# The mask applied as the bias of the exponential, and pairs of exponentials added on POOL, in a masked cross-attention

**Profile.** One profiled execution on the slowest core, in us unless ns is written; L12 is line 12 of the kernel. 1 busy time (PEld: TensorE's weight loads), 2 busy tenths in 40 slices (PEclk: granted clock), 3 DMA queues, 4 the chain that ended last, 5 costly groups with the idle time before them and its releaser, 6 DMA issues. The chain is left out here.

```text
span 853.4 us, 17077 instructions
## 1 busy us (share of the span) xinstructions
PE 693.9 (81%) x7119; PEld 392.7 (46%) x7119; DVE 451.7 (53%) x665; ACT 421.9 (49%) x543; POOL 14.3 (2%) x34
## 2 busy tenths in 40 slices
PE   2669998997998898638967997689999999815498
PEld 1534454443444333324666764545444444413265
DVE  2439899899989889712336144422214140343144
ACT  1546676666566554105321321378888889502121
POOL 2000000000000000000000000000000000010000
PEclk9889999999999999859996999699999999966599
DMA  4372143334013200066200000453433131000400
GB/s 136 109 173 76 51 112 77 110 77 100 26 51 89 50 2 1 2 164 223 99 1 1 1 0 15 115 125 91 97 100 100 61 89 29 2 17 1 148 0 13
DMA packets 53199, 58.30 MB, mean 68 GB/s; under 512 B 9064, under 2 KB 35584, under 8 KB 52608
## 3 DMA queue, kind: packets, MB, share of 16 engines
q1 hardware_dynamic: 53120, 57.17, 24.5%
HBM read 46.34 MB, written 10.81 MB: 67 GB/s over the span
## 5 line engine op out<-in xcount | busy, mean ns | idle before, releaser
L954 ACT ACTIVATE xa_e_ring<-banks 128x1024 f32<-128x1024 f32 x256 | 260.0, 1022 | 97.2 <-PE banks L769 43.9
L762 PE MATMUL banks<-xa_q_blocks,xa_kstack 128*128 128x512 f16 x512 | 176.0, 385 | 4.6 <-issue 2.6
L1065 DVE TENSOR_TENSOR xa_g_ring<-xa_e_ring,xa_gpT 128x1024 f32<-128x1024 f32 x128 | 155.5, 1215 | 33.9 <-ACT xa_e_ring L954 30.8
L781 PE MATMUL banks<-xa_g_ring,xa_v 128*8 128x128 f32 x2048 | 80.3, 275 | 23.7 <-DVE xa_e_sum L1069 20.0
L769 PE MATMUL banks<-xa_negT,ident_bf 128*128 128x512 bf16 x256 | 98.1, 383 | 0.0
L781 PEld LDWEIGHTS banks<-xa_g_ring,xa_v 128*8 128x8 f32 x2048 | 44.1, 89 | 79.0 <-issue 75.0
L781 PE MATMUL banks<-xa_e_ring,xa_v 128*9 128x128 f32 x2048 | 79.8, 274 | 0.0
L1069 DVE TENSOR_TENSOR xa_e_sum<-xa_e_ring 128x1024 f32<-128x1024 f32 x64 | 77.9, 1217 | 0.0
L762 PEld LDWEIGHTS banks<-xa_q_blocks,xa_kstack 128*128 128x128 f16 x512 | 42.7, 98 | 76.3 <-issue 51.7
L781 PEld LDWEIGHTS banks<-xa_e_ring,xa_v 128*9 128x9 f32 x2048 | 43.3, 90 | 53.5 <-issue 53.4
L1036 DVE SCALAR_TENSOR_TENSOR xa_k<-banks,xa_bk,xa_k 128x512 f16<-128x512 f32 x32 | 24.0, 749 | 75.2 <-ACT xa_k L897 75.0
(11 more groups left out here) (280 smaller groups left out, 841.2 us busy)
## 6 DMA issues: line engine op xcount, KB each, us to landing
xa_kstack<-k_scratch SPq DMA_DIRECT2D x64, 256.0 KB, 5.3
xa_ctx_rows<-in_ctx_dram SPq DMA_DIRECT2D x32, 256.0 KB, 3.2
k_scratch<-xa_k SPq DMA_DIRECT2D x32, 256.0 KB, 2.3
xa_mask_i<-in_mask_BxSxS_ik_dram SPq DMA_DIRECT2D x4, 1024.0 KB, 6.6
xa_gp<-in_fside_BxSxS_dram SPq DMA_DIRECT2D x16, 256.0 KB, 3.9
ret_lam_scratch<-ret_lam SPq DMA_DIRECT2D x4, 512.0 KB, 4.8
ret_lamw<-ret_lam_scratch SPq DMA_DIRECT2D x4, 512.0 KB, 5.2
ffn_w<-in_L_ffn_W_dram SPq DMA_DIRECT2D x1, 1024.0 KB
```

The source lines that it names most:

```text
L762: last = nc.tensor.matmul(bank[r][:], cols(kstack[:, b % 2, r, :], c, P), q_blocks[:, b % 2, r, :, :].rearrange("p j t -> p (j t)"), start ...
L781: last = nc.tensor.matmul(bank[4][32 * j:32 * j + VW, r * P:(r + 1) * P], v[:, b % 2, c, 4 * r + j, :], pv_in[:, k, 4 * rr + j, :], start= ...
L954: nc.scalar.activation(e_ring[:, k, :, :].rearrange("p (r c) t -> p r (c t)", r=2), banks[:, 2 * (k % 2):2 * (k % 2) + 2, :], ACT.Exp).the ...
L1065: last = nc.vector.tensor_tensor(g_ring[:, k, :, :], e_ring[:, k, :, :], bcast(weights, 1, 8), ALU.mult)
```

**Starting point.**

- Time (median of 3): 854.75 us
- The profiled execution's own time: 855.06 us
- Its span: 853.4 us
- PE busy: 693.9 us (81%)
- DVE busy: 451.7 us (53%)
- ACT busy: 421.9 us (49%)
- POOL busy: 14.3 us (2%)
- 75 to 315 us (240 us of the masked units): PE, DVE, ACT, POOL busy: 219.3, 218.0, 149.2, 0 us
- First reduction of the mask's rows (L1014), which the first query tile waits for: 19.01 to 21.30 us

**Task.**

```python
q = split_heads(layernorm(x) @ wq_k + wq_b)          # 4 x 16 x 128 x 8
k = split_heads(ctx_1024 @ wk_k + wk_b)              # 4 x 16 x 2048 x 8
v = split_heads(ctx_1024 @ wv_k + wv_b)
logits = einsum('bhqd,bhkd->bhqk', q, k) / sqrt(8)
logits = logits + ((1.0 - mask) * -1e9)[:, None]     # mask: 4 x 128 x 2048, int32
attn = softmax(logits, -1) * group_prob[:, None]     # fside_BxSxS2_0: 4 x 128 x 2048
x = x + merge_heads(einsum('bhqk,bhkd->bhqd', attn, v)) @ wo_k + wo_b
```

**Change tried.** The mask no longer goes through TensorE. One row of it per batch is loaded (16 rows of 128 keys), turned once by TensorE, and becomes a column of 0 or -1e9 for each chunk, which is the bias of the exponential. Since that holds only where all rows of a batch's mask are alike, the whole mask and a copy of it shifted by one row are loaded later on and compared on VectorE, and the result goes into the check at the end of the layer. The addition of the pairs of exponentials moves from VectorE to POOL, with a semaphore of its own (`pairs_out`). The diff, cut to its core:

```diff
                         def score(b, n, c, hf):
 ...
-                                    stop=not masked)
-                                if masked:
-                                    mask_cols = negT[:, b % 2, c, :] if isinstance(c, int) else negT[
-                                        :, b % 2, bass.ds(c, 1), :].rearrange("p a q -> p (a q)")
-                                    last = nc.tensor.matmul(bank[r][:], ident_bf[:], bcast(mask_cols, 1, 4),
-                                                            start=False, stop=True)
+                                    stop=True)
 ...
                     def _(pool):
 ...
+                        if masked:
+                            for n in range(B * NU):
+                                k = n % 4
+                                if k >= 2:
+                                    pool.wait_ge(exp_out, n + 1 + EXP_AHEAD)
+                                    pool.wait_ge(mixed_out, n - 3 + MIXED_AHEAD)
+                                    nc.gpsimd.tensor_tensor(e_sum[:, k - 2, :, :], e_ring[:, k - 2, :, :],
+                                                            e_ring[:, k, :, :], ALU.add).then_inc(pairs_out, 1)
 ...
+                def pairs_through(n):
+                    return 2 * (n // 4) + n % 4 - 1
 ...
                         def mix(b, n, c, k):
 ...
                             if masked and k >= 2:
+                                pe.wait_ge(pairs_out, pairs_through(n))
 ...
-                        def exponentials(n, k):
+                        def exponentials(n, chunk, k):
                             act.wait_ge(scores_out, n + 1)
                             act.wait_ge(mixed_out, n - 3 + MIXED_AHEAD)
-                            if masked and k < 2 and not (isinstance(n, int) and n < 2):
-                                act.wait_ge(weighted_out, n - 1)
+                            if masked and n >= 4:
+                                act.wait_ge(pairs_out, pairs_through(n - 2 if k < 2 else n - 4))
                             nc.scalar.activation(e_ring[:, k, :, :].rearrange("p (r c) t -> p r (c t)", r=2),
-                                                 banks[:, 2 * (k % 2):2 * (k % 2) + 2, :], ACT.Exp).then_inc(exp_out, 1)
+                                                 banks[:, 2 * (k % 2):2 * (k % 2) + 2, :], ACT.Exp,
+                                                 bias=cols(neg, chunk, 1) if masked else 0.0).then_inc(exp_out, 1)
 ...
                         def weigh(b, n, c, k):
 ...
-                            last = nc.vector.tensor_tensor(g_ring[:, k, :, :], e_ring[:, k, :, :],
-                                                           bcast(weights, 1, 8), ALU.mult)
-                            if k >= 2:
-                                last = nc.vector.tensor_tensor(e_sum[:, k - 2, :, :], e_ring[:, k - 2, :, :],
-                                                               e_ring[:, k, :, :], ALU.add)
-                            last.then_inc(weighted_out, 1)
+                            nc.vector.tensor_tensor(g_ring[:, k, :, :], e_ring[:, k, :, :], bcast(weights, 1, 8),
+                                                    ALU.mult).then_inc(weighted_out, 1)
 ...
-                        def alive_rows(b):
-                            dve.wait_ge(mask_in, 16 * (b + 1))
-                            nc.vector.tensor_reduce(alive[:, b:b + 1], mask_i[:, b % 2, :], AX_X,
-                                                    ALU.max).then_inc(alive_out, 1)
 ...
+                        def compare_rows(b):
+                            dve.wait_ge(mask_in, ROWS_IN * (b // 2 + 1))
+                            nc.vector.tensor_tensor_reduce(
+                                mask_rows[:, b % 2, :], mask_rows[:, b % 2, :], next_rows[:, b % 2, :], 1.0, 0.0,
+                                ALU.subtract, ALU.max, unlike[:, b:b + 1]).then_inc(unlike_out, 1)
```

More of the change, by code:

```diff
@@ L492, in perceiver_kernel @@
                              "q_turned", "q_hi_out", "q_parts_out", "q_blocks_out"))
[L493 to L496, removed]
+        keep_out, keep_turned, unlike_out, sides_turned, gpT_out = (
+            sem(n) for n in ("keep_out", "keep_turned", "unlike_out", "sides_turned", "gpT_out"))
+        scores_out, exp_out, weighted_out, pairs_out, mixed_out, acc_out = (
+            sem(n) for n in ("scores_out", "exp_out", "weighted_out", "pairs_out", "mixed_out", "acc_out"))
         (rings_ready, wo_in, q_rows_turned, den_spread, attended, attended_steps, output_summed, q_bound_out,
@@ L503, in perceiver_kernel @@
         x_steps = [sem("x_steps0"), sem("x_steps1")]
-        N_SAFE = 10
+        N_SAFE = 15
         NW = 6
         def cross_attention(layer, w, masked):
-            RANGE, FP16_RANGE, DEAD_RANGE = 80.0, 1000.0, 32.0
+            ROWS_IN = 2 * 7 * 16
+            RANGE, FP16_RANGE, UNSAFE = 80.0, 1000.0, 1000.0
             SCALE = DH ** -0.5
-            W0 = 16 * NW * layer
+            W_ALL = 16 * (NW + B) + 16 * NW * layer
             with ExitStack() as c2:
@@ L542, in cross_attention @@
                 e_ring = sb("e_ring", [P, 4, 8, P])
-                alive = sb("alive", [P, B])
                 if masked:
                     gp = sb("gp", [P, GK])
-                    mask_i = sb("mask_i", [P, 2, S2], I32)
-                    neg = sb("neg", [P, S2], BF16)
-                    neg_scale, neg_bias = sb("neg_scale", [P, B]), sb("neg_bias", [P, B])
                     gpT = sb("gpT", [P, 2, NCH, P])
-                    negT = sb("negT", [P, 2, NCH, P], BF16)
                     g_ring = sb("g_ring", [P, 4, 8, P])
                     e_sum = sb("e_sum", [P, 2, 8, P])
+                    mask_rows = sb("mask_rows", [P, 2, S2], I32)
+                    next_rows = sb("next_rows", [P, 2, S2], I32)
+                    keep_int = sb("keep_int", [B * NCH, P], I32)
+                    keep_rows = sb("keep_rows", [B * NCH, P])
+                    keep_any = sb("keep_any", [B * NCH, 1])
+                    keep = sb("keep", [P, B * NCH])
+                    neg = sb("neg", [P, B * NCH])
+                    not_binary = sb("not_binary", [P, B * NCH])
+                    unlike = sb("unlike", [P, B + 1])
+                    any_key, no_key = sb("any_key", [1, B]), sb("no_key", [1, 1])
                 num = sb("num", [P, B, 512])
@@ L563, in cross_attention @@
                 last_mixed = lambda b: U0 + (b + 1) * NU + MIXED_AHEAD
-                neg_bank = banks[:, 7, :].bitcast(BF16)[:, 0:GK]
                 HALF_STACK = 16 * 4
@@ L592, in load @@
                     if masked:
-                        sp.dma_start(mask_i[:, 0, :], A["mask_BxSxS2_ik1"][0]).then_inc(mask_in, 16)
+                        for b in range(B):
+                            sp.dma_start(keep_int[b * NCH:(b + 1) * NCH, :],
+                                         A["mask_BxSxS2_ik1"][b, 0].rearrange("(c p) -> c p", p=P)).then_inc(w_in, 16)
                 layer_norm(load)
@@ L633, in _ @@
                                 store_keys(b - 1, 1)
-                            if m == 1 and masked:
-                                sp.wait_ge(mask_in, 16)
-                                sp.dma_start(mask_i[:, 1, :], A["mask_BxSxS2_ik1"][1]).then_inc(mask_in, 16)
+                            if masked and m in (GPB + 1, 2 * GPB + 1):
+                                if m > 2 * GPB:
+                                    sp.wait_ge(unlike_out, 2)
+                                for i in range(2):
+                                    rows = A["mask_BxSxS2_ik1"][2 * (m // GPB - 1) + i]
+                                    sp.dma_start(mask_rows[:, i, :], rows).then_inc(mask_in, 16)
+                                    for p0, p1 in ((0, 112), (112, 120), (120, 124), (124, 126), (126, 127)):
+                                        sp.dma_start(next_rows[p0:p1, i, :], rows[p0 + 1:p1 + 1]).then_inc(mask_in, 16)
+                                    sp.dma_start(next_rows[P - 1:P, i, :], rows[0:1]).then_inc(mask_in, 16)
                             if m == 0:
@@ L647, in _ @@
                                 if m:
-                                    sp.wait_ge(sides_turned, 2 * m)
+                                    sp.wait_ge(sides_turned, m)
                                 sp.dma_start(gp[:], A["fside_BxSxS2_0"][b][:, m % GPB * GK:(m % GPB + 1) * GK]
@@ L655, in _ @@
                                 stack(b - 1, 1)
[L656 to L661, removed]
                     @block.gpsimd
@@ L714, in keys_step @@
                             nc.tensor.matmul(bank[6][:], wk[:], ctxT[:], start=True, stop=True).then_inc(k_summed, 1)
-                            if masked:
[L716 to L721, removed]
                         def values_step(b, g):
                             n = G0 + b * GPB + g
[L725 to L729, removed]
+                            bank7_read(b, g)
                             for c in range(CPG):
```

(84 more changed lines are left out.)

**Estimate beforehand.** A loop through POOL was taken to bound each four-unit round: 3.0 us plus two additions of 2.4, 7.8, plus 2.4 for products, 10.2 us. That loses 32 us over 32 rounds, some 8 return at the start: 879 us, range 810 to 905.

**Effect.** New time over old: 1.0545, so slower.

The kernel takes 901.74 us (median of 4 runs, 897.08 to 903.05) against 854.5 us before (median of 4): the ratio of the means is 1.0545, with a 95% interval of 1.0501 to 1.059. It is 47 us slower. The profiled execution took 903.05 us, its span is 901.3 us.

The account below looks back on a forecast made before the run.

Parts of the forecast that it names:

- The direction: Whole kernel: slower, 879 us, range 810 to 905; chance of slower 0.60, faster 0.36, within 0.2% 0.04.
- the mechanism: VectorE's product and POOL's addition each read two SBUF tiles, so they take turns, putting two products (2.4 us) into the loop.
- The length of the addition: One pair addition on POOL over 1024 columns: estimated at 2.4 us, scaled from 128-wide rows to between 1.6 and 3.5.
- the loss in a round: Round of four units: 10.2 us, 1.0 above the round before; over 32 rounds 32 us lost.
- bare loop: Four units' loop through POOL: 3.0 us plus two additions of 2.4 makes 7.8, plus 2.4 for two products, 10.2 us.
- one mixing with its sums, one unit's scores and one exponential: Work in a round besides POOL's two additions: 0.63 + 0.63, 0.69 and 1.02 us, together 3.0 us.
- two whole products: VectorE products added to each four-unit loop because they take turns with POOL's additions: 2.4 us.
- the shorter start: Start of the kernel, where nothing waits for the mask's reduction any more: some 8 us come back.
- The mask's half: TensorE's load from the mask, 8 x 0.383 us in four units, falls away wholly: 98 us.
- The way to a faster time: Rival: POOL and VectorE overlap freely, a round is 8.2 us with projections, kernel 815 us; faster was given 0.36.

**Why the prediction was right, and half as large as it should have been.**

**The direction was right, and so was the mechanism.** It was forecast that the kernel becomes slower, by 24 us to 879 us, since VectorE's product and POOL's addition would take turns. It became 47 us slower, 901.74 us, 3 us inside the upper end of its range (810 to 905). The main cause is that collision. With POOL's 64 additions kept but made of constant tiles, so that no engine waits for them, the kernel still took 898.5 us; with the additions left out it took 798.8 us. With POOL kept just as long (2.29 us) by a fill that reads nothing, and waited for, it took 817.2 us. In these kernels the product's mean is 2.1 us where POOL adds and 1.2 us where it fills or idles.

**They do take turns.** In the changed kernel's trace it is plainest where VectorE computes the layer's check, with tiny operations beside two additions. Its timeline on VectorE, and then POOL's two additions, each in a narrow window:

```profile
372.74 0.49 DVE L1104 TENSOR_SCALAR xa_q_bound<-xa_q_abs,xa_k_most 128x512 f32<-128x512 f32 x1
373.14 0.68 DVE L1106 TENSOR_REDUCE xa_q_most<-xa_q_abs 128x1 f32<-128x512 f32 x1
373.85 1.65 DVE L1107 TENSOR_TENSOR xa_q_most<-xa_q_most,xa_k_most 128x1 f32<-128x1 f32 x1
375.53 0.15 DVE L1108 TENSOR_SCALAR xa_limits<-xa_q_most 128x1 f32<-128x1 f32 x1
375.60 2.26 DVE L1112 SCALAR_TENSOR_TENSOR xa_not_binary<-xa_keep 128x64 f32<-128x64 f32 x1
377.89 0.22 DVE L1114 TENSOR_REDUCE xa_unlike<-xa_not_binary 128x1 f32<-128x64 f32 x1
```
```profile
373.13 2.34 POOL L687 TENSOR_TENSOR xa_e_sum<-xa_e_ring 128x1024 f32<-128x1024 f32 x1 [3.00 <-ACT xa_e_ring L943]
```
```profile
375.44 2.34 POOL L687 TENSOR_TENSOR xa_e_sum<-xa_e_ring 128x1024 f32<-128x1024 f32 x1
```

The first addition ends at 375.47 us. The two-input operation on one element a row begins under it, lasts 1.65 us and ends at 375.50; the kernel before did the same operation in 0.16 us:

```profile
334.86 0.16 DVE L1117 TENSOR_TENSOR xa_q_most<-xa_q_most,xa_k_most 128x1 f32<-128x1 f32 x1
```

The second addition ends at 377.78 us, and the two-input operation on 64 columns at 377.86. The reduction with one input, at 373.14 us under the first addition, took its usual 0.68 us. So these two-input operations did not run slower beside an addition; they waited for its end. The Trainium skill, SBUF — State Buffer, section Who interferes with whom, says that a VectorE instruction with two SBUF inputs contends with a GpSimd instruction that reads SBUF and not with one that only writes it; the trace agrees on both, with 2115 ns beside additions and 1216 ns beside fills. The durations of instructions in a row overlap a little in the trace: undisturbed products start 1.15 us apart and the two additions above 2.31, so that four products and two additions in turns make 9.2 us, and a round of the last batch takes 9.13.

Two SBUF inputs are not the whole condition. In the kernel whose additions nobody waits for, two operations of VectorE with a single SBUF tile were held up too: a copy that began under an addition lasted 2.58 us, where the median of its eight is 0.42, and a product by a column 2.38 us, against 0.49 elsewhere in that trace.

```profile
52.75 2.58 DVE L1025 COPY xa_q_live<-xa_q_rows 128x512 f32<-128x512 f32 x1
...
372.17 2.38 DVE L1103 TENSOR_SCALAR xa_q_bound<-xa_q_abs,xa_k_most 128x512 f32<-128x512 f32 x1
```

**The length of the addition was right.** It was estimated at 2.4 us, between the 1.6 and 3.5 us to which POOL's rows on 128 columns had been scaled; where nothing disturbs it, it takes 2.34 us.

**The term that was sized wrong is the loss in a round.** The forecast put a round of four units at 10.2 us against 9.2 before, 1.0 more, 32 us over the layer. Over the first 29 rounds the average went from 9.16 us to 10.70, 1.5 more. Two things are wrong with the forecast's comparison. Its 10.2 us were a bare loop, and its 9.2 us the average of the kernel before with the projections of the next batch and the changes of batch in it. Like with like, and with TensorE at its full clock, a bare round went from 7.90 to 9.13 us, and one with projections from 8.80 (two in 17.6 us) to 10.12 (two in 20.24): 1.2 to 1.3 us each. The bare loop was also taken 1.1 us too long: it was given one mixing with its sums, one unit's scores and one exponential behind the additions (3.0 us), and the trace has 2.46 us there; and two whole products (2.4 us) for the turns, where each addition is lengthened by 0.99 us, by the product that is running when it starts. That the forecast round came within 0.5 us of the measured average is in part luck: its bare loop was too long, and it left out what else lengthens a round.

**What the forecast left out is TensorE's clock, and the check.** In the changed kernel the granted clock is at its lower level (1.2 GHz) for 56 of the 346 us of the masked units, before for 6 of 296. It falls near the changes of batch and four times in the last batch. There five rounds ahead of the check went from 39.5 to 49.5 us: three of them took 9.13 to 9.26 us, the other two 10.95 and 11.00, and in these two the clock was low, as here for a round that begins at 314.00 us:

```profile
318.74:325.56 6.82, 5.41 (x46) 1.56 (x44) 4.90 (x4) 2.23 (x2) 1.50 (x2) 0.50 0.00 1
```

Before it fell, TensorE had waited 2.62 us for a stretched product; while it was low, a pair of score matmuls took 1.03 us in place of 0.60, and ScalarE waited 2.90 us for scores where it otherwise waits for POOL. There are seven whole stretches of this length; each at the 1.8 us by which these two rounds exceed the others, they would make 13 us, an estimate; no run held the clock, so its share of the loss stays open.

**By batches.** From one copy of the mixed sums to the next a batch took 76.5 and 75.5 us before, and takes 87.6 and 87.1 us now, about 11 us more: 8 to 9 of them in six rounds at 1.3 to 1.5 us, the rest at the change of batch. The last batch, with the check, grew by 16 us (from 69 to 85): beside the five rounds, the check's small two-input operations wait for additions, and the product behind them begins at 378.78 us; TensorE's mixing waited 6.12 us for it. With 11 to 12 us for each of the first three batches that makes the 50 us of the masked units, and the shorter start takes off 6.9 of them, where 8 were forecast.

**The mask's half was forecast to take 98 us off TensorE, and it helps.** With the additions put back on VectorE and the mask left as the exponential's bias, the kernel took 838.5 us, 0.9826 of the time before (0.9792 to 0.9861). The 98 us bring 15, some 7 of them by the earlier start, since VectorE, with 77.9 us of additions and 153.5 us of products, then sets the pace: from 130 to 230 us of that trace it is busy for 96.8 of the 100 us, TensorE for 80.4. The whole change is thus this gain of 15 us and a loss of 63 us by the move to POOL.

**The way to a faster time** that was named, both engines running freely side by side at 815 us, is what happens when POOL fills in place of adding, at 817.2 us. Its round of 8.2 us was right (8.1 with the fills); its condition does not hold where POOL adds.

**What to carry to other kernels.**

Before work moves from a busy VectorE to an idle POOL, count the SBUF inputs of what stays on VectorE: if that has two, and POOL's work reads SBUF, expect them to take turns, as here, where the same addition costs 2.34 us of their common time on POOL and 1.22 us on VectorE. An instruction whose mean doubles while its shape stays the same is the sign to look for in the profile, and "busy" then contains waiting. Here TensorE, made to wait, had a lower clock as well: look at its granted clock before a loss is put down to one cause. To tell a collision from a dependency, keep the suspect's work and take away every wait for it; then keep the waits and take away its reads.

**What the runs showed of the hardware.**

A two-input operation of VectorE on 128 x 1 elements lasted 1.65 us because it began under an addition of POOL, against 0.16 us otherwise: such a wait does not shrink with the operation (one on 64 columns lasted 2.26 us). POOL, too, is held up by VectorE: its median addition is 3.33 us against 2.34 us undisturbed. VectorE's additions that read PSUM and one tile of SBUF (the values' bias) are untouched: five that began under an addition of POOL, in the kernel where nobody waits for it, took 676 to 678 ns, all others there 676 to 692.

An exponential whose bias is a column in SBUF takes 1113 ns, and the same exponential of the unmasked layer 1022 ns, in one and the same trace; over 128 of them that is 11.6 us of ScalarE. The Trainium skill, ScalarE: Activation LUTs, section What ACT_TABLE_LOAD costs, gives about 93 ns for each such operand; the 91 ns here agree.

Not tried: an operation of POOL with a single SBUF input, and additions placed where VectorE works on PSUM only. The fill both reads nothing and adds nothing, so that it is the reading that counts is not shown apart from the adding.
